# Reordered squares and exponentials, one gate product and a new setup order in a chunked recurrent attention kernel

### What is the reference?

```python
# x: 16 sequences x 512 tokens x 128; 8 heads, DK = DV = 128, chunks of C = 64 tokens
xn = layernorm(x)
q, k, v = heads(xn @ Wq.T), heads(xn @ Wk.T), heads(xn @ Wv.T)
g = sigmoid(xn @ Wg.T + bg)                       # one gate per token and head
q, k = rms_norm(q) * qk_gain, rms_norm(k)
attn = softmax(mask(q @ k.T / sqrt(DK)))          # inside a chunk of 64 tokens
y_in = attn @ v
state = state * exp(sum(log g over the chunk)) + k.T @ v     # scan over chunks
y = (y_in + q @ state_before_the_chunk) @ Wo.T
ffn = sigmoid(mix_r(xn) @ W_r.T) * (square(relu(mix_k(xn) @ W_k.T)) @ W_v.T)
out = x + y * silu(ffn)
```

### What was edited?

In the main loop ScalarE takes the fourth `squares` in front of the exp, in every slot. In slot `j == 0` its `r_exp_stage` and `r_ln_stage` go from between the squares to behind the first and second `v_stage`, and VectorE's `r_log_stage` goes from the middle of the softmax to behind `pq_stage`. In slots 1 and 2 the rms factors are turned (`R`) in front of the two `B` instead of at the slot's end. The three gate products with three 0/1 matrices become one product with a matrix of ones, whose masking is done by VectorE, which writes three copies of `log_g`. In the setup Wq is loaded and transposed first, Wk, Wo and Wv are loaded from ScalarE's queue, and the small weights come later. In the last tile VectorE does both parts of `att`, and the last output is made and written in two parts, three tiles and then one.

```diff
 def slot_jobs(g):
+        if j == 1:
+            return a + r + b
         if j == 2:
-            return a + b + p[:HB] + r
+            return a + r + b + p[:HB]
...
 # SyncE, last output
+            last = out[NSEQ - 1].rearrange("(j p) d -> p j d", p=P)
             sp.wait_ge(y_ready, NSEQ)
-            sp.dma_start(out[NSEQ - 1].rearrange("(j p) d -> p j d", p=P), y[:, :, :]).then_inc(y_out, 16)
-            sp.wait_ge(y_out, 16 * NSEQ)
+            sp.dma_start(last[:, 0:NT - 1, :], y[:, 0:NT - 1, :]).then_inc(y_out, 16)
+            sp.wait_ge(y_ready, NSEQ + 1)
+            sp.dma_start(last[:, NT - 1:NT, :], y[:, NT - 1:NT, :]).then_inc(y_out, 16)
...
 # TensorE
             def gate_stage(s):
                 if s < NSEQ:
                     pe.wait_ge(logg_ready, s + 1)
-                    for kind in range(3):
-                        last = pe.matmul(MI[:, kind * NT * H:(kind + 1) * NT * H], span[:, kind, :],
-                                         log_g[:, :, :].rearrange("p j h -> p (j h)"), start=True, stop=True)
-                    last.then_inc(gates_filled, 1)
+                    pe.matmul(MI[:, 0:3 * NT * H], ones[:, :], log_g[:, :, :, :].rearrange("p k j h -> p (k j h)"),
+                              start=True, stop=True).then_inc(gates_filled, 1)
...
             pe.wait_ge(ident_ready, 2)
+            pe.wait_ge(wq_loaded, 16)
+            setup_job(0)
+            setup_job(1)
             xT_stage(0)
-            pe.wait_ge(small_loaded, NSMALL)
-            setup_job(0)
-            pe.wait_ge(wq_loaded, 16)
-            setup_job(1)
+            pe.wait_ge(wk_loaded, 16)
             setup_job(2)
-            pe.wait_ge(wk_loaded, 16)
+            setup_job(3)
             pe.wait_ge(setup_read, 1)
-            z_stage(0)
-            setup_job(3)
+            A(0, 0)
...
                 cross(g)
                 if j == 1:
                     v_stage(s)
+                if j in (1, 2):
+                    R(g + 2)
                 B(g + 1, 0)
                 B(g + 1, 1)
...
                 increment(g, 1)
-                R(g + 2)
+                if j in (0, 3):
+                    R(g + 2)
...
 # ScalarE, main loop
                 squares(g + 2, 0)
-                if j == 0:
-                    r_exp_stage(s)
                 if j == 1:
                     r_sig_stage(s)
                 if j == 3:
                     f_sig_stage(s)
                 squares(g + 2, 1)
-                if j == 0:
-                    r_ln_stage(s)
...
                 squares(g + 2, 2)
                 if j == 3:
                     decay_stage(s + 1)
+                squares(g + 2, 3)
                 act.wait_ge(shifted_ready, g + 1)
                 act.activation(own[g % 2][:, :, :], own[g % 2][:, :, :], ACT.Exp, scale=SCALE).then_inc(exp_ready, 1)
-                squares(g + 2, 3)
...
                 rms_stage(g + 2)
+                if j == 0:
+                    v_stage(g + 1, 0)
+                    r_exp_stage(s)
+                    v_stage(g + 1, 1)
+                    r_ln_stage(s)
...
 # VectorE, main loop
                 dve.tensor_tensor(att[b][CH:P, :, 0:CH], SCh[CH:P, :, 0:CH], kr[CH:P, :, 0:CH], ALU.mult)\
                     .then_inc(lin_ready, 1)
-                if j == 0:
-                    r_log_stage(s)
...
                 if j == 0 and s > 0:
                     y_stage(s - 1)
                 pq_stage(g + 1)
+                if j == 0:
+                    r_log_stage(s)
```

More of the change, by code:

```diff
@@ L81, in build @@
         ident = sb("ident", [P, P])
-        span = sb("span", [P, 3, P])
+        ones = sb("ones", [P, P])
         woT = sb("woT", [P, H, D])
@@ L116, in build @@
         z_l1p = sb("z_l1p", [P, NT, H])
-        log_g = sb("log_g", [P, NT, H])
+        log_g = sb("log_g", [P, 3, NT, H])
         decay = pair("decay", [P, 2, NT, H])
@@ L155, in build @@
         wv_loaded = sem("wv_loaded")
+        ffn_loaded = sem("ffn_loaded")
         small_loaded = sem("small_loaded")
@@ L251, in n_half @@
             return s * 6 + 2 * j + half + 1
-        SPLIT_JOBS = (1, 2, 3, 4, 5, 6, 9, 10)
+        SPLIT_JOBS = (0, 1, 2, 3, 5, 6, 9, 10)
         SETUP = [BK[0][:, :], BK[1][:, :], SC[:, 0:BANK], SC[:, BANK:2 * BANK]]
-        NSMALL = 16 * 8
+        NSMALL = 16 * 4
         def split_dst(n, hi):
-            cols = {1: 0, 2: BANK, 3: HW, 4: HW + BANK, 9: 2 * HW, 10: 2 * HW + BANK}
+            cols = {0: 0, 1: BANK, 2: HW, 3: HW + BANK, 9: 2 * HW, 10: 2 * HW + BANK}
             if n in cols:
@@ L270, in _ @@
             sp.dma_start(xs[0][:, :, :], x[0].rearrange("(j p) d -> p j d", p=P)).then_inc(x_in[0], 16)
-            sp.dma_start(wg_in[:, :], Wg).then_inc(small_loaded, 16)
+            sp.dma_start(wq_in, Wq.rearrange("(h e) c -> e h c", h=H)).then_inc(wq_loaded, 16)
+            sp.dma_start(wg_in[:, :], Wg).then_inc(ffn_loaded, 16)
             for n, w in enumerate((Wr, Wkf, Wvf)):
-                sp.dma_start(ffn_in[:, n, :], w).then_inc(small_loaded, 16)
+                sp.dma_start(ffn_in[:, n, :], w).then_inc(ffn_loaded, 16)
             sp.dma_start(bg_all[:, :], bg.partition_broadcast(P)).then_inc(small_loaded, 16)
-            sp.dma_start(wq_in, Wq.rearrange("(h e) c -> e h c", h=H)).then_inc(wq_loaded, 16)
-            sp.dma_start(wk_in, Wk.rearrange("(h e) c -> e h c", h=H)).then_inc(wk_loaded, 16)
             sp.dma_start(gain_all[:, :], gain.partition_broadcast(P)).then_inc(small_loaded, 16)
@@ L279, in _ @@
             sp.dma_start(mu[:, 1:2], mu_k.rearrange("(p o) -> p o", o=1)).then_inc(small_loaded, 16)
-            sp.dma_start(wo_in[:, :], Wo).then_inc(wo_loaded, 16)
-            sp.dma_start(wv_in[:, :, :], Wv.rearrange("(h e) c -> e h c", h=H)).then_inc(wv_loaded, 16)
             sp.dma_start(xs[1][:, :, :], x[1].rearrange("(j p) d -> p j d", p=P)).then_inc(x_in[1], 16)
@@ L311, in _ @@
                         .then_inc(x_in[s % 2], 16)
+            last = out[NSEQ - 1].rearrange("(j p) d -> p j d", p=P)
             sp.wait_ge(y_ready, NSEQ)
-            sp.dma_start(out[NSEQ - 1].rearrange("(j p) d -> p j d", p=P), y[:, :, :]).then_inc(y_out, 16)
-            sp.wait_ge(y_out, 16 * NSEQ)
+            sp.dma_start(last[:, 0:NT - 1, :], y[:, 0:NT - 1, :]).then_inc(y_out, 16)
+            sp.wait_ge(y_ready, NSEQ + 1)
+            sp.dma_start(last[:, NT - 1:NT, :], y[:, NT - 1:NT, :]).then_inc(y_out, 16)
+            sp.wait_ge(y_out, 16 * (NSEQ + 1))
         @block.tensor
@@ L367, in setup_job @@
                 pb = SETUP[n % 4]
-                if n == 0:
+                if n == 4:
                     for i in range(3):
@@ L372, in setup_job @@
                 elif n < 5:
-                    w = (wq_in, wk_in)[(n - 1) // 2]
+                    w = (wq_in, wk_in)[n // 2]
                     for i in range(HB):
-                        last = pe.transpose(pb[:, i * D:(i + 1) * D], w[:, (n - 1) % 2 * HB + i, :], ident[:, :])
+                        last = pe.transpose(pb[:, i * D:(i + 1) * D], w[:, n % 2 * HB + i, :], ident[:, :])
                 elif n < 7:
@@ L452, in turn @@
                 s, j = divmod(g, NT)
-                pe.wait_ge(att_a_ready, g + 1)
-                pe.wait_ge(att_b_ready, g + 1)
+                if g == NG - 1:
+                    pe.wait_ge(att_a_ready, g + 2)
+                else:
+                    pe.wait_ge(att_a_ready, g + 1)
+                    pe.wait_ge(att_b_ready, g + 1)
                 for half in range(2):
@@ L469, in attend @@
                     need(pe, y_ready, s)
+                if g == NG - 1:
+                    pe.wait_ge(y_ready, NSEQ)
                 for h in range(H):
@@ L504, in _ @@
             pe.wait_ge(ident_ready, 2)
+            pe.wait_ge(wq_loaded, 16)
+            setup_job(0)
+            setup_job(1)
             xT_stage(0)
-            pe.wait_ge(small_loaded, NSMALL)
-            setup_job(0)
-            pe.wait_ge(wq_loaded, 16)
-            setup_job(1)
+            pe.wait_ge(wk_loaded, 16)
             setup_job(2)
-            pe.wait_ge(wk_loaded, 16)
+            setup_job(3)
             pe.wait_ge(setup_read, 1)
-            z_stage(0)
-            setup_job(3)
+            A(0, 0)
+            pe.wait_ge(ffn_loaded, 16 * 4)
             setup_job(4)
             pe.wait_ge(setup_read, 2)
-            A(0, 0)
-            pe.wait_ge(setup_read, 3)
             A(0, 1)
+            pe.wait_ge(setup_read, 5)
+            z_stage(0)
+            A(0, 2)
+            A(0, 3)
             pe.wait_ge(consts_ready, 1)
             gate_stage(0)
-            pe.wait_ge(setup_read, 5)
-            A(0, 2)
-            A(0, 3)
             setup_job(5)
@@ L647, in decay_stage @@
                     act.wait_ge(gates_filled, s + 1)
[L648 to L651, removed]
+                    sums = MI[:, 0:3 * NT * H].rearrange("p (k j h) -> p k j h", k=3, j=NT)
```

(90 more changed lines are left out.)

### What did one profiled run look like?

One profiled execution on the slowest core, in us unless ns is written; L12 is line 12 of the kernel. 1 busy time (PEld: TensorE's weight loads), 2 busy tenths in 40 slices (PEclk: granted clock), 3 DMA queues, 4 the chain that ended last, 5 costly groups with the idle time before them and its releaser, 6 DMA issues.

```text
span 965.2 us, 18030 instructions
## 1 busy us (share of the span) xinstructions
PE 920.4 (95%) x5852; PEld 786.9 (82%) x5852; DVE 727.7 (75%) x1175; ACT 776.0 (80%) x3161; POOL 617.7 (64%) x505
## 2 busy tenths in 40 slices
PE   6889999999999999999999999999999999999996
PEld 5678788888878888788888878888887988878885
DVE  3578686878868688686868868688786869868596
ACT  5778878788788878878788788878878888888762
POOL 0266593847758485593848758485684848669383
PEclk9989999999999999999999999999999999999999
DMA  4212212313212231312313222231312313222230
GB/s 117 100 67 89 96 71 99 111 45 121 89 67 100 87 100 67 98 70 99 111 44 122 89 73 95 96 102 57 122 59 86 110 46 110 89 67 89 89 111 12
DMA packets 40989, 83.69 MB, mean 87 GB/s; under 512 B 3512, under 2 KB 32576, under 8 KB 32704
## 3 DMA queue, kind: packets, MB, share of 16 engines
q1 hardware_dynamic: 40896, 82.53, 24.2%
HBM read 77.80 MB, written 4.72 MB: 85 GB/s over the span
## 4 chain that ended last, share of the span: by engine, by line
PE 79%; DVE 11%; ACT 6%; issue 1%; POOL 1%; SPq 1%; DMA 0%; POOLq 0%; DVEq 0%
PE PJ L329 34%; PE SC L445 11%; PE OUT L473 8%; PE OUT L485 8%; PE BK L459 4%; ACT wqk_in L710 3%; DVE own L1004 3%; PE BK L499 2%; PE BK L500 2%; PE BK L501 2%; DVE own L998 2%; DVE own L995 2%; DVE top L1002 2%; DVE own L994 2%; PE MI L436 1%; PE MI L423 1%
## 5 line engine op out<-in xcount | busy, mean ns | idle before, releaser
L710 ACT ACTIVATE wqk_in<-PJ 128x128 f32<-128x128 f32 x1008 | 263.5, 283 | 32.1 <-PE PJ L329 32.0
L1122 POOL TENSOR_TENSOR att<-own,inv_total 64x512 f32<-64x512 f32 x64 | 122.3, 1910 | 163.4 <-DVE inv_total L1023 142.7
L710 ACT ACTIVATION_READ_ACCUMULATOR wqk_in<-PJ 128x1 f32 x1008 | 216.4, 216 | 0.0
L329 PE MATMUL PJ<-w_hi,xT_hi 128*128 128x512 f32 x384 | 172.8, 450 | 22.8 <-ACT wqk_in L710 22.2
L1095 POOL TENSOR_TENSOR v_lo<-wv_in,v_hi 128x512 fp32r<-128x512 f32 x96 | 148.6, 1571 | 51.4 <-ACT v_hi L636 51.4
L944 DVE TENSOR_TENSOR p_q<-p_raw,spread 128x512 f32<-128x512 f32 x128 | 121.7, 980 | 70.8 <-ACT p_raw L701 68.3
L329 PE MATMUL PJ<-w_lo,xT_hi 128*128 128x512 f32 x384 | 152.4, 397 | 0.0
L329 PE MATMUL PJ<-w_hi,xT_lo 128*128 128x512 f32 x384 | 152.2, 396 | 0.0
L445 PEld LDWEIGHTS SC<-xT,p_q 128*128 128x128 f32 x1024 | 124.1, 192 | 13.5 <-issue 7.7
L473 PEld LDWEIGHTS OUT<-vp,attT 128*128 128x128 f32 x1024 | 125.5, 194 | 6.9 <-issue 1.6
L473 PE MATMUL OUT<-vp,attT 128*128 128x128 f32 x1024 | 126.4, 277 | 0.9 <-ACT attT L741 0.9
(11 more groups left out here) (135 smaller groups left out, 1909.7 us busy)
## 6 DMA issues: line engine op xcount, KB each, us to landing
spread<-factors SPq DMA_DIRECT2D x64, 1024.0 KB, 4.7
xs<-in_x SPq DMA_DIRECT2D x16, 256.0 KB, 5.3
y<-in_x SPq DMA_DIRECT2D x16, 256.0 KB, 2.8
out<-y SPq DMA_DIRECT2D x16, 256.0 KB, 2.3
factors<-rT SPq DMA_DIRECT2D x64, 8.0 KB, 1.3
wqk_in<-in_Wq SPq DMA_DIRECT2D x1, 512.0 KB, 4.6
wqk_in<-in_Wk SPq DMA_DIRECT2D x1, 512.0 KB, 5.7
wo_in<-in_Wo SPq DMA_DIRECT2D x1, 512.0 KB, 4.8
```

The costliest lines, as they stand in the source:

```text
L329: last = pe.matmul(pb[:, :], lhsT, rhs, start=(i == 0), stop=(i == len(hi_lo_pairs) - 1))
L710: last = act.activation(junk[:, i, :], PJ[n % 2][:, i * D:(i + 1) * D], ACT.Square, accum_out=ssq[g % 2][:, k * HB + i:k * HB + i + 1])
L1122: pool.tensor_tensor(att[b][CH:P, :, CH:P], own[b][CH:P, :, :], over(inv_total[b][:, :], CH)[CH:P, :, :], ALU.mult).then_inc(att_b_ready, 1)
```

### What were the times without the change?

| | before |
|---|---|
| time, median of 3 (lowest to highest) | 965.64 us (964.54 to 968.22) |
| the profiled execution: its own time, its span | 966.98 us, 965.2 us |
| TensorE matmul busy (PE) | 920.4 us, 95% |
| ScalarE busy (ACT) | 776.0 us, 80% |
| VectorE busy (DVE) | 727.7 us, 75% |
| GpSimd busy (POOL) | 617.7 us, 64% |
| granted TensorE clock | 0.994 |
| chain that ended last | PE 79%, DVE 11%, ACT 6% |

### What was expected?

The prediction took TensorE, working 95% of the span, to bound the loop, so its waits count. It summed 965.6 + 19 + 5 - 6 - 1 - 4 = 979 us, with a range of 957 to 990 us.

### Did it help?

Run time went up by 3.7%.

The changed kernel takes 1003.03 us (median of 4 runs, 1000.35 to 1004.47) against 966.75 us for the kernel before, measured with it: 36.3 us more, a ratio of 1.037 (95% interval 1.034 to 1.041). It is slower.

The account below looks back on a forecast made before the run.

Parts of the forecast that it names:

- The wait for the squares goes: TensorE, slot 0: the next tile's second B no longer waits 1.12 us for the fourth squares; such waits sum to 22.2 us.
- `k_stage` then waits for `r_log`: Slot 1: k_stage may not overwrite MI before r_log_stage, now behind pq_stage on VectorE, has read it, near 519.7 us.
- `k_stage` comes 1.2 us later in each of 16 sequences, 19 us: TensorE, slot 1: k_stage starts 1.2 us later than before, with the scores behind it; 16 x 1.2 = 19 us lost.
- this collision: VectorE's p_q, no longer held up by GpSimd, takes 1.3 instead of 2.13 us; k_stage only 0.3 us late, time 960 us.
- The later exp: Slot 1: exp about 1 us later, GpSimd's chain to the state behind it; 0.3 us per sequence, 5 us lost.
- Gates 6 us: Gate products shrink from 0.6 us of TensorE to about 0.2 us, 6 us gained.
- last output 1 us: The last output's two ops shrink from 1.4 us to about 0.4 us, 1 us gained.
- setup 4 us: The earlier start of the projections gives back perhaps 4 us.

### Why the kernel became slower, and where the prediction was right and wrong

The main cause is the new place of `r_log_stage` behind `pq_stage` on VectorE. In slot 1 TensorE's `k_stage` overwrites the `MI` bank that `r_log` reads, and stands ahead of the scores in TensorE's order. In the changed kernel it waits 3.0 us for `r_log` in 15 of 16 sequences, 44.9 us in all. That one call moved in the kernel before cost 30.2 us (965.6 to 995.9 us), and the changed kernel with `r_exp`, `r_ln` and `r_log` back in their old places took 945.95 us, 57 us less than the 1003.03 us of the change. Three things make up the size:

- **The wait.** Relative to the scores of slot 0, `k_stage` starts 11.8 us behind their end, against 9.6 us before. So the 1.1 us wait that the change takes away is more than used up.
- **The collision on the way to it.** VectorE's two `p_q` products take 2.93 us, because GpSimd's two `v_scaled` products start 0.11 us ahead of them (530.25 against 530.36 us). In the kernel before VectorE began 0.02 us ahead (517.26 against 517.28 us) and took 2.13 us, while GpSimd took 3.01 us. With GpSimd held back until they are done they take 1.28 us, and the whole kernel 961.44 us. The Trainium skill, page "SBUF — State Buffer", section "Who interferes with whom", says that a VectorE instruction with two SBUF inputs contends with a GpSimd one that reads SBUF, and that issue order decides who blocks. The traces agree: the later starter is the longer one in both orders.
- **The clock.** Behind 10 of the 15 waits of 3.0 us the granted clock fell to 0.5 of full speed, 1.2 GHz, and the scores took up to 3.56 instead of 1.95 us. With TensorE kept busy by 12 useless matmuls during the wait, the clock stayed at full speed and the kernel took 986.33 us: 16.7 us of the loss is the clock alone. The Trainium skill, page "TensorE: Matmul & The Clock Gate", section "What's actually happening", says that this clock goes by how busy TensorE has lately been; the filled wait agrees with that.

Point by point of the prediction:

- The wait for the squares goes: right. It was 22.2 us and is 1.1 us; with the squares alone moved, the kernel took 958.97 us.
- `k_stage` then waits for `r_log`, and the change is slower: right, as to place, engine and direction.
- `k_stage` comes 1.2 us later in each of 16 sequences, 19 us: mechanism right, size wrong, and this is the term of the sum that failed. It came 2.2 us later in each of 15, 33 us (the first sequence has no `y_stage` in slot 0 and no wait). The forecast took `p_q` at its 2.13 us from the kernel before; it took 2.93 us, which is 0.8 us of the 1.0 us missed. That duration was no property of the op but the outcome of a race with GpSimd, in the kernel before decided by 0.02 us. The forecast did name this collision, but only as a way in which the time could become shorter.
- The slower clock was not in the sum at all, and cost 16.7 us. Without it the kernel took 986.33 us, inside the range of 957 to 990 us.
- The later exp costs 0.3 us per sequence, 5 us: roughly right. TensorE's waits for the state rose from 1.3 to 4.2 us, and with the squares alone moved they were 3.8 us.
- Gates 6 us, last output 1 us, setup 4 us gained: right. The gate product went from 0.59 to 0.14 us of TensorE per sequence, 7 us. The last output gave 1.3 us: from the last `k_stage` to the end it was 42.3 us in the filled wait's kernel and 42.4 us in the one with GpSimd held back, whose clocks did not fall there, against 43.6 us before. The first `k_stage` came 4.5 us sooner, but 3.0 us sooner in two other profiles with the same setup.
- Outside the stretch from slot 0's scores to `k_stage`, a sequence without a fall became 0.65 us shorter, where the forecast had 0.1 us. The gate product is 0.45 us of it; shorter gaps at the projections, less the new waits for the state, are the rest, and which part of the change made them was not isolated. Over 15 sequences this is some 8 us of gain that nobody forecast. It is luck that it hid part of the two errors above.

In one sum over the spans: the sequence without a fall grew from 57.64 to 59.20 us, 15 times +1.56 us is 23 us; 9 falls of the clock between the first and the last `k_stage` are 15 us; the setup gave 4.5 us back, and at the end the tenth fall took what the shorter last output gave. That is 33.4 us.

### What carries over to other kernels?

When a small op is moved to the back of an engine's queue, look for who overwrites its input: here a matmul that nobody thinks of as waiting for it stood at the head of TensorE's order. Read a duration from a busy stretch together with what the other engine did at that moment, and price both outcomes of a near tie in start times. And where a change turns several short waits of TensorE into one long one, count the slower clock behind it as a cost of its own; putting work into the wait, or shortening it, gives that part back.

### What did the runs show of the hardware?

- Behind a wait of 3.0 us TensorE's clock fell in 10 of 15 cases and stayed in 5, with the same work before and behind; why these 5 were spared was not tested. It fell 0.4 to 1.2 us after the wait had ended. Waits of 1.75 us (15 times, each preceded by one of 1.1 us) and of 1.3 us (15 times) never did. Each fall cost 1.63 us.
- Two VectorE products of 128 x 512 took 1.28 us alone, 2.13 us when they began 0.02 us ahead of two GpSimd products, and 2.93 us when they began 0.11 us behind; GpSimd's two took 2.04, 3.01 and 2.48 us. Taken one by one, only the first product of the engine that started first kept the length it has alone (0.68 us on VectorE, 1.04 us on GpSimd). Each of the three behind it took 1.5 to 1.6 us on either engine, in both orders, so whoever starts second pays once more. What shifted the start by 0.1 us, a step of 0.71 or 0.72 instead of 0.61 us from VectorE's `att` to the first op of `y_stage`, was seen in all three kernels with `r_log` behind `p_q` and GpSimd free, and in the one with GpSimd held back, but its cause was not tested.
